# Two more slots for raw tiles of W in memory shared with the score stage, and earlier sums of W tiles

### What does this kernel compute?

```python
# x: (32, 128, 2048); cond_128: (32, 128)
h = gelu(gelu(cond @ W0 + b0) @ W1 + b1)
att = softmax(h @ W2 + b2)                      # (32, 8)
agg_w = einsum('bk,koi->boi', att, weight)      # a 128x128 matrix for each batch
agg_b = att @ bias_k
y = einsum('boi,bih->boh', agg_w, x) + agg_b[:, :, None]
rows = y.reshape(-1, 2048)
hits = softmax(rows @ centroids.T / 0.1) > 0.01 # 64 clusters
query_sel, cluster_sel = any(hits, axis=1), any(hits, axis=0)
dense = rows @ W.T + bias                       # W is 2048x2048
out = x + where(query_sel[:, None] & cluster_sel[assignments][None, :], dense, 0)
```

### Which lines change?

The raw tiles get six slots in place of four. The two new ones lie in memory that the score stage used before; its tensors move to the memory that is given up after the scores, and SyncE waits for the last use of them ahead of the first load into a new slot. The slot of a tile is no longer its place in rotation but the one that comes free first in a plan made ahead; the two late slots count from step 288, the fifth unit of the third phase. The tables for W change: from the fourth phase on (W_SUMS) the loads are spread over the steps 68 to 118 and the sums stand at 74 to 124, ahead of the phase's end at 128; the last splits stand two steps earlier. The third phase has a table of its own. A few steps of the score stage move by one or two, and so do the mix and the finish of the last unit but one of each phase.

```diff
-X_RING, W_RING, RAW_RING, C_RING, AGG_RING, FIN_RING, S_RING, Z_RING = 8, 10, 4, 4, 4, 3, 3, 3
+X_RING, W_RING, RAW_EARLY, RAW_RING, C_RING, AGG_RING, FIN_RING, S_RING, Z_RING = 8, 10, 4, 6, 4, 4, 3, 3, 3
...
     if n % UNITS == UNITS - 1:
 
+        MIX_AT[END[n - 1] + 7] = MIX_AT.pop(END[n - 1] + 5)
+        FINISH_AT[END[n - 1] + 8] = FINISH_AT.pop(END[n - 1] + 6)
         MIX_AT[END[n] + 12] = MIX_AT.pop(END[n] + 9)
...
-W_PURE = {"load": (84, 88, 92, 96, 100, 104, 118, 120), "split": (91, 95, 117, 119, 121, 123, 130, 133)}
-W_SUMS = {"load": (68, 76, 84, 96, 118, 120, 124, 126), "sum": (74, 82, 92, 104, 122, 124, 129, 132),
-          "split": (75, 84, 117, 119, 123, 125, 130, 133)}
+W_PURE = {"load": (84, 88, 92, 96, 100, 104, 118, 120), "split": (91, 95, 117, 119, 121, 123, 128, 131)}
+W_FIRST_SUMS = {"load": (68, 76, 84, 96, 106, 116, 121, 125), "sum": (74, 82, 92, 104, 113, 124, 128, 132),
+                "split": (75, 84, 117, 119, 121, 126, 130, 134)}
+W_SUMS = {"load": (68, 76, 84, 92, 100, 106, 113, 118), "sum": (74, 82, 90, 98, 106, 113, 119, 124),
+          "split": (75, 84, 117, 119, 121, 123, 128, 131)}
...
-        plan = W_SUMS if W_SIGN[ph] else W_PURE
+        plan = W_PURE if ph == 1 else W_FIRST_SUMS if ph == 2 else W_SUMS
...
-TURN_AT = {at + 5: pair for pair, at in enumerate(SCORED)}
+TURN_AT = {at + 6: pair for pair, at in enumerate(SCORED)}
...
-ANY_AT, COUNT_AT, SEL_AT = SCORED[-1] + 17, SCORED[-1] + 19, SCORED[-1] + 20
+ANY_AT, COUNT_AT, SEL_AT = SCORED[-1] + 18, SCORED[-1] + 21, SCORED[-1] + 22
...
+LATE = 128 * 2 + 32
...
+    free = [-2] * RAW_EARLY + [LATE] * (RAW_RING - RAW_EARLY)
+    count, last, plan = [0] * RAW_RING, [None] * RAW_RING, {}
+    for at, key in order:
+        usable = RAW_EARLY if at < LATE else RAW_RING
+        slot = min(range(usable), key=lambda i: free[i])
+        count[slot] += 1
+        plan[key] = (slot, count[slot], last[slot])
+        last[slot] = key
...
+                if before is None:
+                    if slot >= RAW_EARLY:
+
+                        sp.wait_ge(dx_used, 4 * PAIRS)
+                        sp.wait_ge(agg_ready, B)
+                        sp.wait_ge(hits_merged, PAIRS)
+                        sp.wait_ge(row_turned_ready, 1)
```

More of the change, by code:

```diff
@@ L143 @@
 DT_AT = {at + 1: pair for pair, at in enumerate(SCORED)}
-TURN_AT = {at + 5: pair for pair, at in enumerate(SCORED)}
[L145 to L148, removed]
+TURN_AT = {at + 6: pair for pair, at in enumerate(SCORED)}
+XC_AT = {at + 8: pair for pair, at in enumerate(SCORED)}
+MIX_DOTS_AT = {at + 12: pair for pair, at in enumerate(SCORED)}
+HITS_AT = {at + 14: pair for pair, at in enumerate(SCORED)}
+MERGE_AT = {at + 17: pair for pair, at in enumerate(SCORED)}
 AGG_AT = {SCORED[b // 2] + (1 if b % 2 == 0 else 5): b for b in range(EARLY)}
@@ L154 @@
 MASK_AT = {END[2 * UNITS + 1]: 1, END[2 * UNITS + 2] - 4: 0}
-ANY_AT, COUNT_AT, SEL_AT = SCORED[-1] + 17, SCORED[-1] + 19, SCORED[-1] + 20
+ANY_AT, COUNT_AT, SEL_AT = SCORED[-1] + 18, SCORED[-1] + 21, SCORED[-1] + 22
 RS_PAIR = 12
-RS_AT = SCORED[RS_PAIR] + 16
+RS_AT = SCORED[RS_PAIR] + 17
 def x_index(n, which):
@@ L204, in c_plan @@
     return plan
+LATE = 128 * 2 + 32
 def raw_plan():
-    order = [(0, kt, 0) for kt in range(KH)]
+    split_at = {tile: at for at, tile in W_SPLIT_AT.items()}
+    sum_at = {tile: at for at, tile in W_SUM_AT.items()}
+    summed_at = {i: at for at, i in ROWS_SUM_AT.items()}
+    order = [(-1, (0, kt, 0)) for kt in range(KH)]
     for at in range(LENGTH):
         if at in ROWS_LOAD_AT:
-            order.append(("rows", ROWS_LOAD_AT[at]))
+            order.append((at, ("rows", ROWS_LOAD_AT[at])))
         if at in W_LOAD_AT:
             ph, kt = W_LOAD_AT[at]
[L215 to L220, removed]
+            order += [(at, (ph, kt, which)) for which in range(len(W_BLOCKS[ph]))]
+    free = [-2] * RAW_EARLY + [LATE] * (RAW_RING - RAW_EARLY)
[6 more added lines that the diff above has]
+        last[slot] = key
+        if key[0] == "rows":
+            free[slot] = summed_at[key[1]]
+        elif key[2] == 1:
+            free[slot] = sum_at[key[:2]]
+        else:
+            free[slot] = split_at.get(key[:2], 0)
+    return plan
+RAW_PLAN = raw_plan()
 def adaln_ffn_kernel(nc, x, xT, w, w_rows, cent, small_in, wk_T, ffn_bias, assignments, out):
@@ L241, in adaln_ffn_kernel @@
         w_lo = sb("w_lo", [P, W_RING, HALF], F32R)
-        w_raw = sb("w_raw", [P, RAW_RING, HALF], F32)
+        w_raw = sb("w_raw", [P, RAW_EARLY, HALF], F32)
         x_raw = sb("x_raw", [P, X_RING, HALF], F32)
@@ L259, in adaln_ffn_kernel @@
         row_turned = sb("row_turned", [ROWS // 2, P], F32)
-        ident = sb("ident", [P, P], F32)
         def sb_early(name, shape, dt):
@@ L277, in adaln_ffn_kernel @@
         att_diag = sb_early("att_diag", [B, B * K], F32)
+        dt_hi = sb_early("dt_hi", [P, 2 * P], F32R)
+        dt_lo = sb_early("dt_lo", [P, 2 * P], F32R)
+        xc = sb_early("xc", [P, 2, 2, NC], F32R)
+        stacked = sb_early("stacked", [P, NC], F32)
+        stacked_r = sb_early("stacked_r", [P, NC], F32R)
+        c_sum = sb_early("c_sum", [P, NC], F32)
+        c_rowsum = sb_early("c_rowsum", [P, NC], F32)
+        scores = sb_early("scores", [P, 2, NC], F32)
+        row_max = sb_early("row_max", [P, 2], F32)
+        neg_max = sb_early("neg_max", [P, 2], F32)
+        exp_sum = sb_early("exp_sum", [P, 2], F32)
+        exp_inv = sb_early("exp_inv", [P, 2], F32)
+        ident = sb_early("ident", [P, P], F32)
         early.close()
@@ L283, in adaln_ffn_kernel @@
         rb = sb("rb", [P, 2, HALF], F32)
[L284 to L295, removed]
+        w_raw_late = sb("w_raw_late", [P, RAW_RING - RAW_EARLY, HALF], F32)
         cut, at = {}, 0
@@ L428, in raw_of @@
         def raw_of(key):
-            return w_raw[:, RAW_INDEX[key] % RAW_RING, :]
+            slot = RAW_PLAN[key][0]
+            return w_raw[:, slot, :] if slot < RAW_EARLY else w_raw_late[:, slot - RAW_EARLY, :]
         def wait_raw(engine, key):
-            engine.wait_ge(w_in[RAW_INDEX[key] % RAW_RING], 16 * (RAW_INDEX[key] // RAW_RING + 1))
+            slot, loads, before = RAW_PLAN[key]
+            engine.wait_ge(w_in[slot], 16 * loads)
         def landed(index, ring):
@@ L518, in wait_raw_free @@
             def wait_raw_free(key):
[L519 to L523, removed]
+                slot, loads, before = RAW_PLAN[key]
+                if before is None:
[4 more added lines that the diff above has]
+                        sp.wait_ge(row_turned_ready, 1)
+                elif before[0] == "rows":
                     sp.wait_ge(rows_summed, before[1] + 1)
@@ L533, in load_w @@
                     wait_raw_free(key)
-                    sp.dma_start(raw_of(key), w[half, cols, kt, :, :]).then_inc(w_in[RAW_INDEX[key] % RAW_RING], 16)
+                    sp.dma_start(raw_of(key), w[half, cols, kt, :, :]).then_inc(w_in[RAW_PLAN[key][0]], 16)
             def load_rows(i):
@@ L538, in load_rows @@
                 wait_raw_free(key)
-                sp.dma_start(raw_of(key), w_rows[i // 2, i % 2, :, :]).then_inc(w_in[RAW_INDEX[key] % RAW_RING], 16)
+                sp.dma_start(raw_of(key), w_rows[i // 2, i % 2, :, :]).then_inc(w_in[RAW_PLAN[key][0]], 16)
             def load_partials(n):
```

### What did one profiled run look like?

One profiled execution on the slowest core, in us unless ns is written; L12 is line 12 of the kernel. 1 busy time (PEld: TensorE's weight loads), 2 busy tenths in 40 slices (PEclk: granted clock), 3 DMA queues, 4 the chain that ended last, 5 costly groups with the idle time before them and its releaser, 6 DMA issues.

```text
span 1432.2 us, 16739 instructions
## 1 busy us (share of the span) xinstructions
PE 1401.8 (98%) x6420; PEld 1160.0 (81%) x6420; DVE 1089.6 (76%) x1148; ACT 395.7 (28%) x500; POOL 87.5 (6%) x173
## 2 busy tenths in 40 slices
PE   6999999999999999999999999999999999999997
PEld 5888888888888788888888878888778888788886
DVE  6886778676765988889879886355488898997776
ACT  5445544564333112222112221010221222211110
POOL 0000000000000000000000001001000000000000
PEclk9999999999999999999999999999999999999998
DMA  8457745656428779879988988999887775887541
GB/s 293 171 198 248 255 143 182 247 204 216 170 87 331 274 275 349 300 285 344 324 291 311 350 296 317 303 358 336 296 311 268 273 276 196 303 302 257 201 143 74
DMA packets 112464, 370.92 MB, mean 259 GB/s; under 512 B 12528, under 2 KB 24960, under 8 KB 112384
## 3 DMA queue, kind: packets, MB, share of 16 engines
q1 hardware_dynamic: 89328, 285.95, 56.5%
q0 software_dynamic: 23056, 83.90, 15.4%
HBM read 281.70 MB, written 88.09 MB: 258 GB/s over the span
## 4 chain that ended last, share of the span: by engine, by line
PE 86%; DVE 6%; DMA 4%; issue 2%; ACT 1%; SPq 0%; POOL 0%; DVEq 0%; ACTq 0%; POOLq 0%
PE z_ps L1250 75%; PE e_ps L1215 6%; PE e_ps L1174 4%; DMA w_raw<-in_w 3%; DVE w_lo L871 1%; DVE w_raw L866 1%; DMA partial_n<-c_buf 1%; DVE c_buf L883 1%; DMA x_raw<-in_xT 1%; DVE temp L919 1%; DVE temp L911 1%; DVE z_lo L892 1%; DVE x_lo L859 0%; DVE x_raw L841 0%; PE e_ps L1191 0%
## 5 line engine op out<-in xcount | busy, mean ns | idle before, releaser
L1250 PE MATMUL z_ps<-w_hi,x_hi 128*128 128x512 f32 x1792 | 560.6, 393 | 15.2 <-ACT w_hi L721 8.7
L1250 PE MATMUL z_ps<-w_lo,x_hi 128*128 128x512 f32 x1792 | 556.2, 391 | 2.1 <-DVE w_lo L871 2.1
L1250 PE MATMUL z_ps<-w_hi,x_lo 128*128 128x512 f32 x1792 | 555.2, 390 | 0.0
L1250 PEld LDWEIGHTS z_ps<-w_lo,x_hi 128*128 128x128 f32 x1792 | 337.2, 188 | 75.2 <-DVE w_lo L871 3.7
L1250 PEld LDWEIGHTS z_ps<-w_hi,x_hi 128*128 128x128 f32 x1792 | 329.7, 189 | 82.0 <-issue 10.8
L1250 PEld LDWEIGHTS z_ps<-w_hi,x_lo 128*128 128x128 f32 x1792 | 337.4, 188 | 71.4
L707 ACT CAST x_hi<-x_raw 128x1024 fp32r<-128x1024 f32 x80 | 84.2, 1052 | 576.0 <-PE z_ps L1250 549.6
L883 DVE TENSOR_TENSOR c_buf<-c_buf,z_ps 128x1024 f32<-128x1024 f32 x95 | 114.5, 1218 | 81.3 <-PE z_ps L1250 80.2
L911 DVE TENSOR_TENSOR temp<-temp,e_ps 128x1024 f32<-128x1024 f32 x63 | 76.8, 1218 | 75.1 <-PE e_ps L1215 74.9
L721 ACT CAST w_hi<-w_raw 128x1024 fp32r<-128x1024 f32 x56 | 58.6, 1050 | 178.8 <-DVE w_raw L866 142.2
L859 DVE TENSOR_TENSOR x_lo<-x_raw,x_hi 128x1024 fp32r<-128x1024 f32 x80 | 97.5, 1219 | 4.1 <-ACT x_hi L707 4.1
(11 more groups left out here) (109 smaller groups left out, 936.7 us busy)
## 6 DMA issues: line engine op xcount, KB each, us to landing
x_raw<-in_xT SPq DMA_DIRECT2D x190, 512.0 KB, 6.5
w_raw<-in_w SPq DMA_DIRECT2D x96, 512.0 KB, 5.9
c_buf<-partial_m SPq DMA_DIRECT2D x64, 512.0 KB, 5.1
fin<-in_x SPq DMA_DIRECT2D x64, 512.0 KB, 5.4
out<-fin POOLq DMA_DIRECT2D x63, 512.0 KB, 4.9
partial_m<-c_buf POOLq DMA_DIRECT2D x32, 512.0 KB, 2.9
w_raw<-in_w_rows SPq DMA_DIRECT2D x32, 512.0 KB, 4.6
partial_n<-c_buf POOLq DMA_DIRECT2D x32, 512.0 KB, 6.8
```

Source lines behind the costliest of these rows:

```text
L1250: last = nc.tensor.matmul(z_of(n)[:, c, :], xt[:, s, kt * P:(kt + 1) * P], wt[:, j % W_RING, c * BANK:(c + 1) * BANK], start=(kt == 0 and ...
```

### How fast was the old version?

| what | before |
|---|---|
| median of 3 runs (lowest to highest) | 1429.38 us (1429.19 to 1430.3) |
| the profiled execution, its own time | 1434.05 us |
| its span | 1432.2 us |
| TensorE matmuls busy | 1401.8 us, 98% of the span |
| VectorE busy | 1089.6 us, 76% |
| ScalarE busy | 395.7 us, 28% |
| chain that ended last: PE, DVE, DMA | 86%, 6%, 4% |
| chain: loads of w_raw | 3% |
| DMA moved | 370.92 MB, mean 259 GB/s |

### What was expected?

The prediction took TensorE to bound the kernel, its matmuls busy 1401.8 of 1432.2 us. About 7 of 9 us from late W tiles and perhaps 1 us of the mix's waits: 1429.4 less 7.5, about 1422 us, range 1417 to 1429.

### What happened to the run time?

About level: a run takes 0.43% less time than it did.

The changed kernel takes 1423.8 us (median of 9 runs, 1421.18 to 1425.27) against 1429.38 us; the ratio is 0.9957 with a 95% interval of 0.9947 to 0.9967, so it is faster, by 5.6 us between the medians. One execution of each was profiled: before 1434.05 us, which is more than any timed run of it in that comparison, after 1421.59 us. The difference of those two, 12.5 us, is therefore larger than that of the medians; the traces are used for where the time lies, the medians for how much it is.

What follows compares the result with a forecast made beforehand.

Steps and rivals of the forecast that it cites:

- about 7 us come back from late raw tiles of W: At the borders of phases: of some 9 us of waits and clock loss hanging on late W tiles, about 7 us come back.
- 7 us and 1 us were put together as 7.5: Whole kernel: about 7 us from late W tiles and perhaps 1 us of the mix's waits, taken as 1429.4 less 7.5.
- The change spreads these loads and makes all sums before the border: Fifth phase's end: loads spread over some fifty steps, which six slots allow; 4 sums of 1.22 us leave VectorE's crowded steps.
- 2.57 us waits for x, not W: Stretch from 1000 to 1030 us: a further 2.57 us is a wait for x and not for W.
- The 2.5 us at 834 us: Border of phases at 834 us: 2.53 us lost as the next phase's first unit waits for split W tiles.
- allowed the mix 1 us: The mix: perhaps 1 us of its waits comes back.
- The steps of the scores shift off the bounding path: Score stage: its steps shift off the path that bounds the kernel; no time was put on it.
- The other side, fuller DMA engines in the fifth phase: Fifth phase, DMA already 0.97 busy: earlier loads delay x and partials, the 2.57 us wait doubles, about 1433 us; slower 0.07.

### Why the forecast of 1422 us came close, and which of its steps did not hold

**The main cause of the gain is the two more slots, by themselves.** With the six slots and the plan that gives them out put into the kernel before, and every step left as it was, it took 1421.2 us for 1430.8 us (ratio 0.9935); the whole change has 0.9957. The forecast had about 7 us come back from late raw tiles of W, and that was the right place: TensorE was idle 10.8 us at the borders of phases in the profiled execution before and 0.0 us after. The time of 1422 us, 1.8 us from the measured 1423.8, came close by luck, as two of its terms were missed by some 4 and 6 us with opposite signs (below). Its own sum was loose too: 7 us and 1 us were put together as 7.5, and losses read in an execution of 1434.05 us were taken off a median of 1429.4 us.

**"The change spreads these loads and makes all sums before the border": only the smaller part.** The forecast named the new steps as the mechanism and the slots as what allows them. It was the other way round: in the fifth phase SyncE needed 12.0 us to issue six raw tiles, 8.9 us of it waiting for one slot, and 3.5 us with six slots under the old table; the 2.9 us that TensorE waited for w_lo at that phase's end went with the slots alone. Putting the old table of the later phases back into the change cost 0.0024, about 3.4 us. The new steps with four slots were not run, so what they would bring without the slots stays open.

**"2.57 us waits for x, not W": wrong.** The tile that TensorE waited for there, x_lo, the low part of x, stood behind two sums of raw tiles of W in VectorE's order, and VectorE stood 9.7 us at the first sum for a load that was issued at 1011 us. With the slots alone 1.2 us of the wait were left; with the new steps as well it is gone. The forecast left it out of the gain.

**The 2.5 us at 834 us were read as a wait for split W tiles: TensorE stood at the mix, the product of a finished block with its 128x128 matrix, and waited for z_lo, the low part of that block.** The forecast allowed the mix 1 us. The late raw tile was behind it all the same: VectorE stood 3.4 us at a sum of W tiles before it came to z_lo, and with the slots alone this wait fell to 0.6 us. Moving the mix later in the kernel before, and nothing else, gave a ratio of 0.9992 with an interval that holds 1; with the mix put back to its old steps in the changed kernel the ratio rose by 0.0026, some 2 to 4 us. Its worth depends on the tables beside it.

**"The steps of the scores shift off the bounding path": wrong, and the largest miss.** The change moves the steps of the cluster scores one or two later. The scores of a pair then come behind other work in VectorE's order (a dx_lo tile and the agg_w matrix of a batch), and TensorE waits 3.9 us for them in the first phase, for 0.5 us before, with a loss of clock of 1.7 to 3.1 us behind the wait. With these steps alone put back the kernel took 1417.8 us for 1423.8 us. So the rest of the change gained some 12 us, for which the forecast had 7.5, and the scores gave about 6 back, which it had put at nothing; that the two misses nearly cancelled was luck.

**The other side, fuller DMA engines in the fifth phase, came to nothing.** From 980 to 1000 us they are busy 1.03 for 0.97, and TensorE is busy 20.00 of 20 us.

The steps from one kernel to the next, in parts of the time before: slots 0.0065, the later mix on top of them nothing (0.0002 the other way), the new tables 0.0024, the score steps a loss of 0.0044. In this order they lead to the measured 0.9957 by construction; in another order the shares differ, as with the mix, which is worth 0.0026 when it is the last to be added. The intervals of the ratios reach 0.0010 to 0.0017 to either side.

### What carries over to other kernels?

When a queue issues loads in program order, each behind a wait for its buffer, look first at how long an issue took: one load that waited 8.9 us for its slot held two loads of x behind it here, and two more slots were worth more (0.0065) than new steps for the same loads (0.0024). A wait for one tile can belong to another: follow the chain through the in-order engine to the instruction that stood still. And where several operations share a step, a shift by one step can change their order; look at who stands behind whom on the engine before calling it off the path.

The Trainium skill's page "Perfetto Trace Analysis", section "Optimization Strategy", says that the same gap coming again on the engine that should be saturated can mean too few buffers for the next tile; the borders of this kernel agree, with 10.8 us of such gaps before and 2.9 us with the two slots alone.

### What did the runs show of the hardware that was not expected?

A standstill of TensorE of 3.2 us cost more than itself, and not always the same: the granted clock over the 8 us behind it took 1.7 us in one execution and 3.1 us in another. The nine runs of the change, which have that wait, spread over 4.1 us, and the four with the score steps put back over 0.6 us; the 1.4 us between the two losses are a part of that, and what else makes the spread was not isolated.

A DMA share of 1.03 and 0.95 (980 to 1000 us, and 864 to 1000 us after the change) did not delay TensorE, which was busy 20.00 of 20 and 136.00 of 136 us in them. In these stretches it was when a load was issued that counted, and not how full the DMA engines were.
